# A selective-scan block with experts on one core: convolutions made two taps at a time, and a pass of delta's factors moved to ScalarE

## The diff under test

The four taps of each convolution are made in two parts of two taps, in units 4 and 5 and in units 6 and 7 of B1 and B2; before, a convolution stood whole in unit 5 and in unit 7 of B1, and in unit 4 and in unit 7 of B2. The pass (e + 1) - 1 over `soft`, which VectorE made in A2, is gone; ScalarE makes 1 + e into `aux` in its place, and its next pass makes 1 - aux instead of -aux.

```diff
--- before.py
+++ after.py
@@ -555,8 +555,10 @@
 
             def sign_rest(b, q):
 
+                act.wait_ge(delta_added, 16 * (3 * (b - 1) + 2))
+                nc.scalar.activation(aux[:, :, :], soft[:, :, :], ACT.Identity, bias=1.0).then_inc(soft_one, 1)
                 act.wait_ge(soft_one, b)
-                nc.scalar.activation(aux[:, :, :], aux[:, :, :], ACT.Copy, scale=-1.0).then_inc(rest_signed, 1)
+                nc.scalar.activation(aux[:, :, :], aux[:, :, :], ACT.Identity, scale=-1.0, bias=1.0).then_inc(rest_signed, 1)
 
             def prep_end(b, q, dh):
 
@@ -893,11 +895,6 @@
                 nc.vector.tensor_tensor(bcs[2 * NBC:3 * NBC, q, cols], bc_source(b, th)[0:NBC, :],
                                         bcs[NBC:2 * NBC, q, cols],
                                         ALU.subtract).then_inc(prep_free if b else head_low, 1)
-
-            def prep_one(b, q):
-
-                dve.wait_ge(delta_added, 16 * (3 * (b - 1) + 2))
-                nc.vector.tensor_scalar(aux[:, :, :], soft[:, :, :], 1.0, -1.0, ALU.add, ALU.add).then_inc(soft_one, 1)
 
             def prep_du(b, q):
                 dve.wait_ge(delta_added, 48 * b)
@@ -1179,8 +1176,6 @@
                         residual(i, 0)
                     if slot == "B0" and p:
                         prep_norm(m_step, i + 1, q1)
-                    if slot == "A2" and p:
-                        prep_one(i + 1, q1)
                     if slot == "A3" and p:
                         prep_du(i + 1, q1)
                     if slot == "B3" and h:
@@ -1261,15 +1256,17 @@
                     last = nc.tensor.transpose(prep_bank[:, i * P:(i + 1) * P], xn[:, th * QB + i, :], ident[:, :])
                 last.then_inc(prep_full, 1)
 
-            def prep_conv(b, k):
+            def prep_conv(b, k, part):
 
                 dh, th = k // TH, k % TH
-                prep_slot(b, P_CONV + k)
-                for tap in range(TAPS):
+                if part == 0:
+                    prep_slot(b, P_CONV + k)
+                for tap in range(part * TAPS // 2, (part + 1) * TAPS // 2):
                     last = nc.tensor.matmul(prep_bank[:, :], tapw[:, tap, dh * P:(dh + 1) * P],
                                             xnT[:, th * BANK + tap:th * BANK + tap + BANK],
                                             start=(tap == 0), stop=(tap == TAPS - 1))
-                last.then_inc(prep_full, 1)
+                if part == 1:
+                    last.then_inc(prep_full, 1)
 
             def prep_z(b, k):
                 dh, th = k // TH, k % TH
@@ -1445,8 +1442,8 @@
                     if slot == "B1" and unit < TH:
                         prep_turn(i + 1, unit)
 
-                    if at in (("B1", 5), ("B1", 7), ("B2", 4), ("B2", 7)):
-                        prep_conv(i + 1, (0 if slot == "B1" else 2) + unit // 7)
+                    if slot in ("B1", "B2") and unit >= 4:
+                        prep_conv(i + 1, (0 if slot == "B1" else 2) + unit // 6, unit % 2)
                     if slot == "B0" and i == 0 and 3 <= unit < 7:
                         head_z(unit - 3)
                     if at in (("B3", 7), ("A0", 4)):
```

## The program it belongs to

```python
xz = jnp.einsum('bsd,ed->bse', xn, in_w)
xi, z = jnp.split(xz, 2, axis=-1)
xc = conv(pad(transpose(xi)), conv_w)                          # 4 taps, depthwise
xs = jax.nn.silu(jnp.transpose(xc + conv_b, (0, 2, 1)))
xp = jnp.einsum('bsd,ed->bse', xs, xproj_w)
delta = jax.nn.softplus(xp[..., :1] * dt_w[:, 0] + dt_b)
Bm, Cm = xp[..., 1:1 + d_state], xp[..., 1 + d_state:]
dA = jnp.exp(delta[..., None] * A)
dBx = delta[..., None] * Bm[:, :, None, :] * xs[..., None]
h = dA_t * h + dBx_t                                           # scan over t, 16 states
y_t = jnp.einsum('bdn,bn->bd', h, C_t)
out = (y + xs * D) * silu(z) @ out_w^T + residual
```

## Baseline

| | |
|---|---|
| time, median of 3 | 1844.62 us (1841.24 to 1844.79) |
| the profiled execution's own time | 1843.87 us |
| its span | 1842.0 us |
| TensorE (PE) busy | 1500.5 us, 81% |
| VectorE (DVE) busy | 1525.9 us, 83% |
| ScalarE (ACT) busy | 1282.6 us, 70% |
| chain that ended last | PE 43%, DVE 37%, issue 10%, DMA 5%, ACT 4% |
| spreads waiting for VectorE (PE bc_bank L1307 <- DVE hs L916) | 183.4 us in 75 waits |
| VectorE waiting for spreads (L938 and L916 <- PE L1307) | 22.8 us in 13, 8.6 us in 4 |

### One profiled run, no edit

How to read it: one execution, slowest core, us unless ns; L and a number is a source line. 1 busy time by engine, 2 the same in 40 slices (tenths; PEclk the granted TensorE clock), 3 DMA queues, 4 the chain that set the end, 5 groups by cost and what they waited for, 6 DMA issues and landing times.

```text
span 1842.0 us, 21268 instructions
## 1 busy us (share of the span) xinstructions
PE 1500.5 (81%) x7346; PEld 968.7 (53%) x7346; DVE 1525.9 (83%) x2216; ACT 1282.6 (70%) x2327; POOL 350.5 (19%) x420
## 2 busy tenths in 40 slices
PE   6363356966688999789988998799988887999998
PEld 3120023533355666456655565566655665777776
DVE  3999999899999989998999989998999999413220
ACT  3454445863678778777977787777877785676865
POOL 0001101220122212222222222212222222211222
PEclk9675578977798999899998999899999998999999
DMA  3257645984488668976798669876797787543444
GB/s 94 57 114 145 140 103 109 190 170 91 96 161 159 119 129 171 175 135 126 151 181 155 129 121 184 161 133 126 149 190 139 140 160 136 106 79 59 69 81 80
DMA packets 86698, 240.06 MB, mean 130 GB/s; under 512 B 7565, under 2 KB 34240, under 8 KB 67520
## 3 DMA queue, kind: packets, MB, share of 16 engines
q0 software_dynamic: 58320, 223.37, 63.8%
q1 hardware_dynamic: 28272, 15.34, 2.9%
HBM read 11.14 MB, written 4.19 MB: 8 GB/s over the span
## 4 chain that ended last, share of the span: by engine, by line
PE 43%; DVE 37%; issue 10%; DMA 5%; ACT 4%; POOL 0%; POOLq 0%; DVEq 0%; ACTq 0%
DVE hs L926 13%; PE ffn_bank L1347 12%; PE ffn_bank L1359 10%; DVE hs L938 7%; DVE hs L916 7%; PE prep_bank L1269 5%; PE bc_bank L1359 4%; DMA ypost<-hs 4%; PE bc_bank L1307 3%; PE bc_bank L1347 2%; DVE fn L968 1%; ACT wout_tmp L616 1%; PE side_bank L1334 1%; PE prep_bank L1277 1%; DVE du L904 1%
## 5 line engine op out<-in xcount | busy, mean ns | idle before, releaser
L926 DVE TENSOR_TENSOR_SCAN hs<-dA,hs 128x1024 f32<-128x1024 f32 x256 | 571.7, 2274 | 0.2
L1347 PE MATMUL ffn_bank<-fnT,w1s 128*128 128x512 f32 x928 | 481.2, 638 | 67.6 <-ACT hid L624 52.1
L1359 PEld LDWEIGHTS ffn_bank<-w2s,hid 128*128 128x128 f32 x3328 | 411.9, 195 | 32.9 <-issue 22.6
L1359 PE MATMUL ffn_bank<-w2s,hid 128*128 128x128 f32 x3328 | 412.4, 278 | 0.0
L1307 PE MATMUL bc_bank<-bcs,sel 96*128 96x512 bf16 x512 | 215.4, 428 | 219.2 <-DVE hs L916 183.4
L624 ACT ACTIVATE hid<-ffn_bank 128x512 f32<-128x512 f32 x464 | 267.4, 599 | 101.7 <-PE ffn_bank L1347 98.9
L1347 PEld LDWEIGHTS ffn_bank<-fnT,w1s 128*128 128x128 f32 x928 | 182.2, 203 | 265.9 <-issue 150.1
L938 DVE TENSOR_TENSOR hs<-hs,bc_bank 128x1024 f32<-128x1024 f32 x256 | 301.3, 1213 | 23.6 <-PE bc_bank L1307 22.8
L451 POOL DMA_DIRECT2D ypost<-hs x128 | 109.5, 855 | 1108.2 <-DVE hs L938 1091.3
L616 ACT ACTIVATE wout_tmp<-ffn_bank,wt 128x128 f32<-128x128 f32 x832 | 236.2, 379 | 119.0 <-PE ffn_bank L1359 118.8
L462 POOL DMA_DIRECT2D xres<-wout_tmp x256 | 240.9, 1062 | 371.4 <-ACT wout_tmp L616 331.9
(11 more groups left out here) (187 smaller groups left out, 1377.8 us busy)
## 6 DMA issues: line engine op xcount, KB each, us to landing
ypost<-hs POOLq DMA_DIRECT2D x128, 1024.0 KB, 7.1
xres<-wout_tmp POOLq DMA_DIRECT2D x256, 256.0 KB, 7.7
delta<-aux POOLq DMA_DIRECT2D x14, 1024.0 KB, 13.3
delta<-soft POOLq DMA_DIRECT2D x7, 1024.0 KB, 13.3
piX<-in_x SPq DMA_DIRECT2D x8, 512.0 KB, 4.3
xres<-in_x SPq DMA_DIRECT2D x8, 512.0 KB, 10.7
out<-xres SPq DMA_DIRECT2D x8, 512.0 KB, 7.3
w1s<-in_w SPq DMA_DIRECT2D x1, 1024.0 KB, 6.4
```

Source lines behind the costliest of these rows:

```text
L926: last = nc.vector.tensor_tensor_scan(h[:, dh, :], dA[j % 3][:, dh, :], h[:, dh, :], 0.0, ALU.mult, ALU.add)
L1347: nc.tensor.matmul(ffn_bank[bank][:, :], w1s[:, e, fc * P:(fc + 1) * P], fnT[f][:, th * BANK:(th + 1) * BANK], start=True, stop=True).then ...
L1359: last = nc.tensor.matmul(ffn_bank[bank][:, tb * C:(tb + 1) * C], hid[:, v, fc, tb * P:(tb + 1) * P], w2s[:, e, fc, :], start=(fc == 0), s ...
```

## Timing with the edit

Change in run time: +1.2%.

The changed kernel took 1865.24 us (1862.42 to 1867.14, 4 runs) against 1844.3 us (1841.24 to 1844.79): 1.0116 times as long, with an interval of 1.01 to 1.0131, so 20.9 us slower by the medians. Its profiled span is 1860.6 us, 18.6 us over that of before.

A forecast was written before the change was run, and what follows sets the result against it. The prediction took VectorE, nearly full from batch step 3 on (187.44 us of 200), to bound those steps. Its terms, 1844.6 + 16 - 7 + 1, gave about 1854 us, range 1841 to 1866.

The forecast's parts named there:

- 16 for a stall: B1 and B2, steps 3 to 6: TensorE waits for ScalarE's copy, VectorE's spread comes 2 us later; 16 us lost in all.
- -7 for a pass: VectorE loses its pass of 1.20 us in seven steps, 8.4 us, of which 7 us are taken as gain.
- +1 for a later add: Third add to delta leaves up to 1.9 us later, the next batch's exp may wait; 1 us lost over seven steps.
- in steps 0 to 2 ScalarE is free to copy and nothing stalls: B slots of steps 0 to 2 have no experts, so the split was to cost no stall there.
- ScalarE's wait for `gap`: In A2 ScalarE gains 1.9 us of work seven times; its wait of 1.95 us soon after was to take that up.
- The way named for a faster kernel: TensorE's slack hides the stall, shorter units 5 and 7 remove VectorE's waits in eight slots; near 1830 us, faster 0.16.

## Review

### Why the prediction had the direction right and the size too small

The forecast was 1854 us, 9 us slower (its terms, 16 for a stall, -7 for a pass, +1 for a later add, give 1854.6); measured were 1865.24 us, 20.9 us slower. The traces of before and after differ by 18.6 us: +16.4 by a stall of TensorE (forecast 16), about +13.9 by TensorE's lower clock in six slots (7.0, 3.6 and 3.3 us, forecast nothing), -6.7 by the pass (forecast -7), and -5.0 elsewhere, 3.8 us of it ahead of the first scan. So the loss is the stall and the clock, and what the forecast lacked is the clock. In what follows, the lag is how far the scans of the changed kernel are behind those of before. A step of the pipeline has the slots B0 to B3 and A0 to A3, a slot eight units on TensorE, and a spread is the row of B or C that TensorE spreads over 128 partitions for VectorE.

- **The main cause is the stall of TensorE on the one bank of the convolutions, and it was foreseen.** Cutting each convolution in two moved the start of the second convolution from unit 7 to unit 6, ahead of ScalarE's copy of the first, which is queued behind the weighing of unit 6's own product. TensorE stood 1.89 us there (2.17 us in one slot), VectorE's spreads came late, the lag grew by 2.0 to 2.1 us in each such slot, and with ScalarE's copy put ahead of the weighing, and nothing else changed, the kernel took 1843.97 us and not 1865.24 (1.0017 times the kernel before and not 1.0116, so 18 us by the ratios). Forecast were 16 us for the eight slots of steps 3 to 6; they grew the lag by 20.1 us, 16.4 us by the stall (eight times 2.0 to 2.1) and some 3.6 us because in B1 of steps 5 and 6 TensorE was granted only 0.79 of its clock behind the wait, against 1.00 in step 3. The stall itself was forecast well; its term lacked the clock.
- **The step that failed is "in steps 0 to 2 ScalarE is free to copy and nothing stalls", which put the loss there at nothing.** ScalarE was nearly free, TensorE waited 0.35 us for it in B2; but in B2 of steps 1 and 2 the split put the router's logits between the halves of the first convolution, and TensorE stayed at 1.2 GHz through all of it: the logits took 3.42 us and not 1.85, and the two taps behind them 3.76 us, where they take 1.88 at the higher clock. The lag grew by 4.0 and 3.0 us, 7.0 us that the sum did not have. With whole convolutions in those steps it grew by 0.6 us together and the kernel took 1855.76 us (5 us less by the ratios); with the split kept and the logits moved behind the taps it fell by 0.9 us and the kernel took 1856.35 us (9 us less). That the clock was the lower one there is measured. What kept it down is not: where the logits stand between the halves it rose some 12 us after the first tap in five slots of six, elsewhere after 2.4 to 5.6 us in all eight, but with the logits moved it rose before TensorE came to the place where they had stood. The forecast had only asked which engine waits for which, with lengths read from one late step, where the clock is nearly always the higher one (0.96 in the stretch it used); before the change the early steps had 0.77 (210 to 405 us) and 0.84 (405 to 600 us).
- **The 7 us gained by VectorE's pass are there, and the net of the move is less.** The lag fell by 1.09 to 1.14 us in A2 of each of steps 0 to 5, 6.7 us; the seventh pass, in step 6, gave nothing (0.0 us with the pass moved alone). With the pass moved alone and the convolutions whole the kernel took 1837.98 us against 1841.46: 3.5 us by the medians, 0.2 to 5 us by the interval, 6.8 us in the one profiled span. The loss of 1 us put on the later third add to delta did not show as such: ScalarE's wait for that DMA was 13.9 us and had been 15.2. ScalarE's wait for `gap`, which the forecast had named as the slack for the longer pass, fell in sum from 38.4 us to the 21.6 us of the first line below, from the waits of the changed kernel (total, times, longest).

```profile
ACT gap L593 <- DVE gap L992: 21.6, 8, 4.1
...
ACT dA L580 <- DMA delta<-aux: 13.9, 3, 10.8
```

- **The way named for a faster kernel,** in which TensorE's slack hides the stall and the shorter units 5 and 7 free VectorE of its waits of 1.8 us, did not come: in step 3 that wait became 3.7 us. With ScalarE's copy put first, which takes the stall away, VectorE still waited 2.22 us there. (Its 8 us and eight waits of 1.8 us would make 1822 us and not the 1830 that it named.)
- **The last part is the clock again.** The lag grew by 1.6 us in A2 of step 6 and by 1.6 us in B1 of step 7, where the granted clock was 0.50 for over 3 us and had been 1.00. Both losses appear with the split alone too. With only the logits moved, the clock in A2 of step 6 was the higher one and the loss there was gone; with the pass moved alone both places had the higher clock and neither loss. Why the low stretch falls into these slots in one kernel and not in another is open.

### What to carry to other kernels

When a piece of TensorE's work is cut and its first half moves earlier, ask what frees the buffer it begins with, and where that release stands in the other engine's queue: here a copy of 0.7 us queued behind the weighing of the very product that TensorE made just ahead cost 2 us in each of eight slots, and swapping two entries of ScalarE's queue gave 18 us back. Read the granted clock of each stage before using lengths of one stage for another; here the lower clock in six slots made about 13.9 us, more than the error of the forecast. When an edit is meant to show what moves the clock, look whether the clock changed before or behind the edited place. And a part that gains (the pass on ScalarE) is best timed apart from a part that loses.

### What the runs showed of the hardware

- In step 2 of the changed kernel TensorE was granted 0.50 of its clock, 1.2 GHz, through 12 us in which it was busy for 11.59 us; with the logits behind the taps it was busy 8.00 of 8 us and was granted 0.88. The rows (stretch, its length, busy time of TensorE, its weight load, VectorE, ScalarE and GpSimd, granted clock, DMA share, GB/s), changed kernel first:

```profile
447.00:459.00 12.00, 11.59 (x27) 6.39 (x27) 9.24 (x7) 0.28 (x1) 0.84 (x1) 0.50 0.54 109
```

```profile
447.00:455.00 8.00, 8.00 (x32) 4.41 (x31) 8.00 (x6) 2.58 (x2) 0.84 (x1) 0.88 0.56 115
```

  A busy engine by the profile is thus no sign of the higher clock: in the first stretch 16 narrow products (128x8) stood among the wide ones, in the second they came after them, though the clock had risen before TensorE came to them. The Trainium skill, page "TensorE: Matmul & The Clock Gate", section "Part 1: The HAM clock gate", says that the slow clock is the default and that activity of the array releases it. The second stretch agrees (3.33 us for the first pair of taps, 1.88 us for the next); in the first the engine was busy nearly all the time and the release did not come.
- A wait of 1.89 us of TensorE was followed by a stretch at the lower clock in step 6 (0.79 over 8 us) and not in step 3 (1.00), with the same instructions around it; with whole convolutions in steps 0 to 2 and the same wait in all eight slots, step 6 had 1.00. The same page, section "HAM oscillation", tells of a kernel whose TensorE falls back to the slow clock in its waits for DMAs between bursts of work; the changed kernel has such a fall behind a wait for ScalarE, in two of the eight slots with the stall.
- The same instructions in B2 of step 1 cost 0.8 us of lag in the kernel with the split alone and 4.0 us in the changed kernel, as the clock rose at the logits in the one and behind the second pair of taps in the other. A loss by the clock can so differ by 3 us in one place between two kernels that do the same there.
- A busy TensorE can also be at the lower clock late in the program: from 1371.00 to 1374.40 us of the changed kernel it was busy all 3.40 us at 0.50, where the kernel before had 1.00 in the same place of the slot, and the slot took 1.6 us longer.
